# Attention's last three VectorE steps and output products by halves of the columns, and the next layer's first weight tile loaded in four paced pieces

### What is the reference?

```python
for sw, cw, cb in layers:                 # 4 layers; modes 20 x 20, 32 channels
    x1 = irfft2(einsum('bixy,ioxy->boxy', rfft2(x)[:, :, :20, :20], sw))
    x2 = einsum('bchw,oc->bohw', x, cw) + cb
    x = gelu(x1 + x2)
h = fc2(gelu(fc1(x)))                     # one number per pixel; rows are tokens, 64 wide

# attention, on the layer-normalised h
k, v, sr = hn @ Wk, hn @ Wv, sigmoid(hn @ Wr)
# scan over time, carries p, q, o:
#   y = (A * p + E * v) / (A * q + E)
x = h + (sr * y) @ Wo
# channel mix, then layer norm, then the experts, then layer norm
```

### What does the change do?

The reciprocal, the multiplication by the sigmoid and the multiplication by the numerator are done for columns 0 to 255, and then for columns 256 to 511; `y_in` is signalled after each half. TensorE takes the `wo` products of the first half (t = 0) after the first signal and those of the second after the second, and signals once per half. Apart from that, `stage_next` is loaded in four column pieces of 160 KB: the first when the transform over w has ended, the others after 2, 4 and 6 of the 12 groups of the transform over h. GpSimd's wait is adapted to the count.

```diff
@@ -489,9 +489,9 @@
             for b, w in ((1, "wk"), (2, "wv"), (4, "wr")):
                 mm(bank(b), cut[w], hT, start=True, stop=True).then_inc(kvr_ps, 1)
             keep_warm(WARM[2])
-            pe.wait_ge(y_in, 1)
-            for h in range(4):
-                for t in range(2):
+            for t in range(2):
+                pe.wait_ge(y_in, t + 1)
+                for h in range(4):
                     q = slice(64 * t, 64 * t + 64)
                     ins = mm(part(bank(5), h)[q], by_row(past_p)[:, h, q], cut["wo"], start=True, stop=True)
                 ins.then_inc(wo_ps, 1)
@@ -724,12 +724,14 @@
             step(tt(den, past_e, q_all[:, 0:TOK], ALU.mult))
             tt(den, den, now_e, ALU.add).then_inc(den_in, 1)
             dve.wait_ge(den_in, 1)
-            step(nc.vector.reciprocal(den, den))
-            dve.wait_ge(sig_sb, 1)
-            step(tt(den, den, r_sb, ALU.mult))
-            dve.wait_ge(pool_y, 3)
-            tt(past_p, past_p, den, ALU.mult).then_inc(y_in, 1)
-            dve.wait_ge(wo_ps, 4)
+            for t in range(2):
+                half = slice(TOK // 2 * t, TOK // 2 * (t + 1))
+                step(nc.vector.reciprocal(den[:, half], den[:, half]))
+                dve.wait_ge(sig_sb, 1)
+                step(tt(den[:, half], den[:, half], r_sb[:, half], ALU.mult))
+                dve.wait_ge(pool_y, 3)
+                tt(past_p[:, half], past_p[:, half], den[:, half], ALU.mult).then_inc(y_in, 1)
+            dve.wait_ge(wo_ps, 2)
             tt(x1, ht, bank(5), ALU.add).then_inc(x1_in, 1)
             dve.wait_ge(x1_in, 1)
             layer_norm(x1, dev, ln_in)
@@ -843,7 +845,7 @@
                         spread(l, n)
                 if l + 1 < LAYERS:
 
-                    pool.wait_ge(staged[0], l * 16 + 16)
+                    pool.wait_ge(staged[0], 16 + 16 * STAGE_PIECES * l)
                     pool.wait_ge(mix_ps, l * 15 + 5)
                     for n in range(5):
                         spread(l, n)
@@ -878,7 +880,11 @@
                     sp.dma_start(stage_last[0:64, :], t["sw"][l, 256:320]).then_inc(staged[2], 16)
                     if l + 1 < LAYERS:
                         sp.wait_ge(y_ps, l * 32)
-                        sp.dma_start(stage_next, t["sw"][l + 1, 0:128]).then_inc(staged[0], 16)
+                        for i in range(STAGE_PIECES):
+                            if i:
+                                sp.wait_ge(f2_ps, 12 * (l - 1) + 2 * i)
+                            c = slice(SW // STAGE_PIECES * i, SW // STAGE_PIECES * (i + 1))
+                            sp.dma_start(stage_next[:, c], t["sw"][l + 1, 0:128, c]).then_inc(staged[0], 16)
                 wait_copied(sp, l, 15)
                 for m in range(2):
                     load_v(sp, l, 0, m)
```

### What does the profiler show before the change?

How to read it: one execution, slowest core, us unless ns; L and a number is a source line. 1 busy time by engine, 2 the same in 40 slices (tenths; PEclk the granted TensorE clock), 3 DMA queues, 4 the chain that set the end, 5 groups by cost and what they waited for, 6 DMA issues and landing times.

```text
span 443.7 us, 20325 instructions; the slowest of 8 cores (439.4 to 443.7 us)
## 1 busy us (share of the span) xinstructions
PE 412.2 (93%) x9437; PEld 298.5 (67%) x9437; DVE 248.2 (56%) x439; ACT 202.1 (46%) x307; POOL 223.9 (50%) x169
## 2 busy tenths in 40 slices
PE   7998999999999989998999999989999999899991
PEld 3564889999558879994688899936875222344461
DVE  4565586637476748374678274835550000785686
ACT  1730545750024468310344781103447998536542
POOL 3593798975809986956298967300004000131043
PEclk9999999999999999999999999998999999999997
DMA  5933010030220100303111010041230000000000
GB/s 91 238 86 133 19 36 20 9 92 4 63 90 19 49 10 5 92 4 92 61 34 33 10 27 10 3 122 39 67 88 24 2 1 1 0 0 1 1 1 24
DMA packets 12868, 18.89 MB, mean 43 GB/s; under 512 B 4808, under 2 KB 8944, under 8 KB 12784
## 3 DMA queue, kind: packets, MB, share of 16 engines
q1 hardware_dynamic: 10320, 16.22, 13.3%
q10 hardware_dynamic: 2272, 1.34, 1.4%
q0 software_dynamic: 192, 0.03, 0.2%
HBM read 10.78 MB, written 0.26 MB: 25 GB/s over the span
## 4 chain that ended last, share of the span: by engine, by line
PE 68%; DVE 14%; DMA 7%; SPq 4%; POOL 3%; issue 3%; ACT 2%; ACTq 0%; DVEq 0%; POOLq 0%
PE ps L1104 15%; PE ps L1005 9%; PE ps L1023 9%; PE ps L1089 8%; PE ps L1074 7%; PE ps L1055 5%; PE ps L1158 4%; PE ps L1142 4%; DMA modes<-modes 4%; SPq L391 3%; DVE arena L1246 3%; PE ps L1084 2%; DVE arena L1313 2%; DMA arena<-x 1%; DMA arena<-sw 1%
## 5 line engine op out<-in xcount | busy, mean ns | idle before, releaser
L1223 ACT ACTIVATE arena<-ps,arena 128x1024 f32<-128x1024 f32 x64 | 71.3, 1116 | 124.0 <-PE ps L1104 124.0
L320 POOL TENSOR_TENSOR modes<-arena 128x512 f32<-128x512 f32 (+1 forms) x78 | 103.8, 1373 | 38.3 <-ACT arena L1223 38.3
L1313 DVE STREAM_TRANSPOSE arena<-ps 128x512 f32<-128x512 f32 x128 | 83.4, 694 | 64.5 <-PE ps L1074 58.9
L1104 PEld LDWEIGHTS ps<-arena 64*64 64x64 f32 x4096 | 87.8, 135 | 25.4 <-issue 9.4
L1104 PE MATMUL ps<-arena 64*64 64x64 f32 x4096 | 82.7, 221 | 4.9 <-issue 2.7
L1074 PE MATMUL ps<-modes,arena 40*64 40x320 f32 x512 | 58.5, 445 | 5.6 <-DMA modes<-modes 5.6
L1246 DVE STREAM_TRANSPOSE arena<-modes 128x1024 f32<-128x1024 f32 x42 | 49.0, 1210 | 25.1 <-PE ps L1005 23.4
L1089 PE MATMUL ps<-arena 64*64 64x512 f32 x384 | 58.9, 599 | 0.0
L1005 PE MATMUL ps<-arena 128*64 128x80 f32 x1536 | 55.2, 233 | 1.9 <-DVE arena L1246 0.9
L1005 PEld LDWEIGHTS ps<-arena 128*64 128x64 f32 x1536 | 53.9, 138 | 3.0 <-DVE arena L1246 1.4
L1204 ACT ACTIVATE modes<-ps 128x320 f32<-128x320 f32 x96 | 46.0, 485 | 9.1 <-PE ps L1005 3.3
(11 more groups left out here) (165 smaller groups left out, 481.4 us busy)
## 6 DMA issues: line engine op xcount, KB each, us to landing
modes<-modes SPq DMA_DIRECT2D x56, 100.0 KB
arena<-sw SPq DMA_DIRECT2D x4, 640.0 KB, 5.4
arena<-sw SPq DMA_DIRECT2D x12, 160.0 KB, 2.3
arena<-tail_w SPq DMA_DIRECT2D x7, 225.5 KB, 2.7
arena<-sw SPq DMA_DIRECT2D x4, 320.0 KB, 4.1
modes<-modes ACTq DMA_DIRECT2D x8, 100.0 KB
arena<-x SPq DMA_DIRECT2D x16, 48.0 KB
modes<-sw SPq DMA_DIRECT2D x1, 640.0 KB, 11.3
```

What stands on the lines that cost most here:

```text
L320: nc.gpsimd.tensor_tensor(fold_buffer(u, q).rearrange("p (h w) -> p h w", w=32)[:, rows], src[:, 0, rows], src[:, 1, rows], ALU.subtract i ...
L1104: m = mm(bank(OUT_PAIRS[n % 3] + i)[cols, 64 * h:64 * h + 64], z_row(n // 4, a ^ i, z0)[q], back_w[q, q], start=False, stop=h == 7)
L1223: nc.scalar.activation(dst, src, ACT.Gelu, bias=cb if l else cb_raw[:, 0:1]).then_inc(x_ready, 2)
L1313: nc.vector.transpose(z_place(half, jh, jl, oh), bank(z_banks(n)[jh])).then_inc(z_sb, 1)
```

### What were the times without the change?

| what | value |
|---|---|
| time, median of 3 | 445.13 us (444.17 to 461.32) |
| the profiled execution | 445.53 us, span 443.7 us on the slowest core |
| spans of the eight cores | 439.4 to 443.7 us, granted clock 0.985 to 0.994 |
| TensorE busy | 412.2 us, 93% |
| VectorE, ScalarE, GpSimd busy | 248.2, 202.1, 223.9 us |
| chain that ended last | TensorE 68%, VectorE 14%, DMA 7%, SyncE's issues 4% |
| the VectorE steps of the change (L727, L729, L731) | one of each, in the last 60 us of the span |

### What did the forecast say?

TensorE was taken to bound the transform over h, and VectorE then TensorE the attention's end. With 0.0 us from pacing and 1.1 us lost in the tail, 445.13 us became 446.2 us, range 444.9 to 447.5 us.

### What happened to the run time?

The kernel needs nearly the same time, 0.41% more.

The change makes the kernel slightly slower. The ratio of the times, changed to before, is 1.0041 with a 95% interval of 1.0025 to 1.0056. The medians of 20 runs each are 447.06 us (444.93 to 492.16) after and 445.09 us (443.46 to 491.83) before. In absolute terms 1.0041 of 445.09 us is 1.8 us more, and the interval runs from 1.1 to 2.5 us. The runs at the high end were disturbed, with a lower TensorE clock on one die, and the ratio leaves them out.

The account below looks back on a forecast made before the run.

Parts of the forecast that it names:

- the load in pieces is worth nothing: Layers, transform over h: TensorE is busy 13.40 of 13.40 us with or without the transfer, so pacing gives back 0.0 us.
- VectorE would stand still for the numerator and end about 1.8 us later: End of attention: numerator ready only at 396.56 us, second reciprocal queued behind that wait; VectorE ends at 399.62 us.
- The predicted stall: End of attention: VectorE, done with the first half's first multiplication at about 394.9 us, waits some 1.7 us for GpSimd's numerator.
- 1.72 us was forecast: VectorE's reciprocal of 256 columns, from 0.12 us for 8 columns and 3.35 us for 512.
- half of the products would be hidden, 0.61 us of 1.22 us: Output products at attention's end: only eight of 16 left after VectorE, 0.61 us against 1.22 us, ending at about 400.25 us.
- the predicted 1.1 us: End of the output products: about 400.25 us against about 399.1 us before, with all that follows shifted by this.
- The way to no loss that I named: Layers and tail: paced load relieves other engines more than TensorE's rows show, and the tail loses less; then 444.7 us.
- The other part of that way: Tail: it loses less because VectorE's steps no longer overlap GpSimd's; part of the 444.7 us case.

### Why the direction of the prediction was right, and its size too small

The main cause: a VectorE step that needs GpSimd's numerator came to stand ahead of the second half's reciprocal, six half steps cost VectorE more than three whole ones, and the early start of the output products gave nothing back. Take the stretch from the start of the denominator's last step to the start of the residual addition. VectorE's signal for the last products comes 7.77 us after its start, against 5.88 us before, and from that signal to the residual addition it still takes 1.31 us, against 1.33 us. That makes the stretch 9.08 us instead of 7.21 us, which is 1.87 us, and the whole kernel's ratio of 1.0041 is 1.8 us. With the attention changed alone, and the load left as it was, the stretch was 9.08 us too and the ratio 1.0057 (1.0032 to 1.0082).

**That the load in pieces is worth nothing.** The argument was that TensorE is busy for all of the 13.40 us of the transform over h, with or without the transfer. It still is. With the load in pieces alone the kernel took 0.998 of the time before (0.9955 to 1.0004). So they are no part of the loss. A gain of up to 0.45% is not excluded, and this stays open; the whole change at 1.0041 against the attention alone at 1.0057 leans the same way, and isn't clear of the noise either.

**That VectorE would stand still for the numerator and end about 1.8 us later.** This was right, and it sets the direction. GpSimd needs three steps of 1.27 to 1.32 us for the numerator and starts together with the reciprocal. Behind a full reciprocal of 3.35 us this was out of sight; behind one of 1.75 us it is a wait of 1.23 us, and VectorE takes its instructions in order, so the second reciprocal waits too. The last signal comes 1.89 us later. With the wait moved behind both reciprocals the stretch falls from 9.08 to 8.13 us. With the eight products issued by turns behind the last signal in both kernels, moving the wait takes it from 9.10 to 7.90 us: the place of the wait is worth 1.20 us. The predicted stall was about 1.7 us and the measured one 1.23 us. The difference is that the first half's multiplication took 1.04 us, not 0.42 us, since it ran beside a GpSimd step; that shifted time from the wait into the multiplication, and the sum stayed. The reciprocal of 256 columns took 1.75 us where 1.72 us was forecast. That forecast took 0.12 us for 8 columns from the chain of waits, which shows only a part of the step; in the timeline of the kernel before it takes 0.19 us, and with that the same sum gives about 1.75 us.

The Trainium skill, in SBUF — State Buffer, section "SBUF: two separate sides", says that a VectorE instruction with two SBUF inputs and a GpSimd instruction that reads SBUF exclude each other for a whole instruction. By that rule, the traces agree in kind: the multiplication is 1.03 to 1.04 us long beside GpSimd, and 0.42 us alone. They don't quite agree in degree. The multiplication ends at 391.69 us, 0.29 us after the end of GpSimd's step at 391.40 us, which is less than its own 0.42 us, and GpSimd's next step starts at 391.48 us, before that end, and takes 1.32 us instead of 1.27 us. (A span on GpSimd is rough in these profiles.)

**That half of the products would be hidden, 0.61 us of 1.22 us.** This is the step that failed. I took the cost of one half of the products as half of that of all. It is 1.21 us, so nothing was saved, and the predicted 1.1 us became 1.8 us. The halves were never one behind the other. Columns 0 to 255 feed output partitions 0 to 63, and columns 256 to 511 feed 64 to 127 (`by_row` in the kernel), so half of the columns is four products on one half of the output partitions. Such four take 1.21 us with nothing beside them. Before, the loop went by turns to the two halves, both rows of four ran side by side, and all eight took 1.22 us. The change took one row out from behind the last signal and left the other as long as it was.

Two runs bear on this:

- With only the loops turned around in the kernel before, so that all four products of one half are issued ahead of the other four, the second four began 0.58 us after the first. The eight took 0.58 + 1.21 = 1.79 us, and the stretch grew from 7.21 to 7.75 us.
- With all eight products by turns after the last signal in the changed kernel, nothing hidden, the stretch was 9.10 us against 9.08 us, on the two cores whose clock did not fall. On the six others TensorE's granted clock fell to 0.50 for about 3.4 us, and the way from the denominator to the end was 1.0 to 1.2 us longer. TensorE had been idle for some 2.2 us ahead of the products, on the two cores as on the six. With the early start the last idle time was 1.05 us and the clock stayed at 1.00 there on all eight cores. So the early start may have kept the clock up. That is not shown: no run varies the idle time alone, and the ratios (1.0057 without the early start, 1.0041 with it) have intervals that overlap.

The Trainium skill, in TensorEngine Tiling (Array Packing), section "Key Properties", says that tiles of the array work independently and that different tiles can load weights and multiply in parallel. The traces agree: with the two halves of the output partitions by turns four records are in flight at once, two of each half, and eight products take 1.22 us, as long as four on one half take alone (1.21 us).

**The way to no loss that I named** was that the paced load would relieve the layers. The times give it at most 0.45%, and in the whole change it did not turn the sign. The other part of that way, that VectorE's steps would no longer overlap GpSimd's, did not come true either: the first half's multiplication overlapped a GpSimd step and took 1.04 us.

With the wait behind both reciprocals and the products by turns behind the last signal, the stretch is 7.90 us, 0.69 us over that of before. This is the price of six half steps against three whole ones. With the 1.20 us of the wait it makes up the whole 1.87 us, within 0.02 us. The largest part of the 0.69 us is the two multiplications by the sigmoid, 1.03 + 0.42 us against 1.04 us for the whole one, which ran beside GpSimd too.

### What carries over to other kernels?

Before a chain of steps is cut into halves, look at when each step's other input is ready: a step that waits for a second engine must not stand in an in-order queue ahead of work that could have filled the wait. Before half of a group's time is booked as hidden, look whether its two halves already run side by side: then the half that is left costs as much as the whole did. Where both halves are ready, keep the order in which neighbouring products write different partitions. When TensorE is made to wait longer, look at its granted clock too. For a change of 2 us in 445 us, measure the stretch between two fixed instructions in the trace as well as the total, as the cores alone differ by more in when they reach it.

### What was not expected of the hardware?

- Eight fp32 products of 64 x 128 took 1.22 us when they went by turns to the lower and the upper 64 output partitions, and 1.79 us when four of one half were issued before four of the other. Four on one half took 1.21 us. In the second case the upper half's first record began 0.58 us after the lower half's first, ahead of three records of the lower half that were issued before it. The granted clock was 1.00 in these stretches, the 2.4 GHz level.
- With TensorE idle for some 2.2 us ahead of these products, the granted clock fell to 0.50 (1.2 GHz) on six of eight cores, for about 3.4 us. In the other traces, with 1.06 us or less idle ahead of them on the slowest core, it stayed at 1.00 there on all eight.
- The same VectorE multiplication of 256 columns took 0.42 us with GpSimd quiet and 1.03 to 1.04 us when it started 0.52 us into a GpSimd multiplication. With 512 columns it also took 1.04 us, started 0.77 us into a GpSimd step, and 0.69 us alone.
- The eight cores, with the same program and no exchange, reached the denominator's last step up to 4.3 us apart (387.6 to 391.9 us) in one execution.
